# Attention row maxima: all score pairs copied to bf16 by ScalarE, none read from PSUM by VectorE

### Which function is being tuned?

```python
x = x + xattn(layernorm(x), ctx_768, Wq, bq, Wk, bk, Wv, bv, Wo, bo)   # the block of the change
x = x + fp4_ffn(layernorm(x), ...)
x = x + bit_attention_and_ffn(layernorm(x), ctx_768, ...)
x = x + experts(layernorm(x), ...)

# xattn
q = (query @ Wq + bq).reshape(B, Nq, H, D).transpose(0, 2, 1, 3)
k = (key_value @ Wk + bk).reshape(B, Nkv, H, D).transpose(0, 2, 1, 3)
v = (key_value @ Wv + bv).reshape(B, Nkv, H, D).transpose(0, 2, 1, 3)
attn = jnp.clip(jnp.einsum('bhqd,bhkd->bhqk', q, k) * scale, -CLAMP, CLAMP)
attn = jax.nn.softmax(attn, axis=-1)
x = jnp.einsum('bhqk,bhkd->bqhd', attn, v).reshape(B, Nq, Cq)
return x @ Wo + bo
```

### Which lines change?

All 32 pairs of a batch are copied by ACT to bf16; the direct maxima by DVE (12 a batch) and their semaphore go. DVE folds the copies in three parts of 12, 12 and 8 pairs. The folds inside the tiles start at tile 4 where they started at tile 6; the last part is at tiles 11 to 13, as it was. On ACT the third copy of a tile stands between the second copy and the next exponential. The renumbering of pairs goes, and the peaks, exponentials and clamps stay in their places.

```diff
-    moved = sb("moved", [P, 2 * (NT * PR // 3), 2, KV], BF16)
+    moved = sb("moved", [P, NT * PR, 2, KV], BF16)
...
-    FOLDS = ((0, 12), (12, N_MOVED))
-    FOLD_AT = {6: ((0, 0),), 7: ((0, 1),), 8: ((0, 2),), 9: ((0, 3),), 11: ((1, 0),), 12: ((1, 1), (1, 2)), 13: ((1, 3),)}
+    FOLDS = ((0, 12), (12, 24), (24, U))
+    FOLD_AT = {4: ((0, 0),), 5: ((0, 1),), 6: ((0, 2),), 7: ((0, 3),), 8: ((1, 0),), 9: ((1, 1),), 10: ((1, 2), (1, 3)), 11: ((2, 0),), 12: ((2, 1), (2, 2)), 13: ((2, 3),)}
...
             def peak(b, u, bank=None):
...
-                if u >= back and by_scalar(u - back):
-                    pe.wait_ge(peaks_moved, b * N_MOVED + turn_of(u - back) + 1)
-                elif u >= back:
-                    pe.wait_ge(peaks_read, b * N_READ + turn_of(u - back) + 1)
+                if u >= back:
+                    pe.wait_ge(peaks_moved, b * U + u - back + 1)
...
                     for u in searched(c) if following else ():
-                        if by_scalar(u):
-                            move(b + 1, u)
+                        move(b + 1, u)
...
-            def peak(b, u, bank=None):
-                v.wait_ge(peaks, b * U + u + 1)
-                if bank is None:
-                    bank = ps_p[:, u % 2, :]
-                nc.vector.tensor_reduce(top[:, unit(u), :], bank[:, 0:2 * KV].rearrange("p (h k) -> p h k", h=2),
-                                        AX.X, ALU.max).then_inc(peaks_read, 1)
...
                     nc.vector.scalar_tensor_tensor(probs[:, c % W, :], probs[:, c % W, :], 1.0, floor_bank(c, following), ALU.min, ALU.max).then_inc(probs_clamped, 1)
-                    for u in searched(c) if following else ():
-                        if not by_scalar(u):
-                            peak(b + 1, u)
...
-            for u in range(U):
-                if not by_scalar(u):
-                    peak(0, u, first_banks[u % len(first_banks)])
-                if u in (20, 23, 26, 29):
-                    fold(0, 0, (20, 23, 26, 29).index(u))
-            for k in range(len(folded) + 1):
-                fold(0, 1, k)
+            for part in range(len(FOLDS)):
+                for k in range(len(folded) + 1):
+                    fold(0, part, k)
```

More of the change, by code:

```diff
@@ L561, in attend @@
     w_in, dve, c_ready, o_whole = sem("w_in"), sem("dve"), sem("c_ready"), sem("o_whole")
-    peaks, peaks_read, peaks_moved = sem("peaks"), sem("peaks_read"), sem("peaks_moved")
+    peaks, peaks_moved = sem("peaks"), sem("peaks_moved")
     pos_done = sem("pos_done")
@@ L579, in attend @@
     OWN_ROWS = 6
-    N_MOVED = 2 * (U // PER_TILE)
-    N_READ = U - N_MOVED
-    FOLDS = ((0, 12), (12, N_MOVED))
-    FOLD_AT = {6: ((0, 0),), 7: ((0, 1),), 8: ((0, 2),), 9: ((0, 3),), 11: ((1, 0),), 12: ((1, 1), (1, 2)), 13: ((1, 3),)}
+    FOLDS = ((0, 12), (12, 24), (24, U))
+    FOLD_AT = {4: ((0, 0),), 5: ((0, 1),), 6: ((0, 2),), 7: ((0, 3),), 8: ((1, 0),), 9: ((1, 1),), 10: ((1, 2), (1, 3)), 11: ((2, 0),), 12: ((2, 1), (2, 2)), 13: ((2, 3),)}
     WIDTHS = (KV, 78, 40, 20)
@@ L594, in searched @@
         return range(PER_TILE * c, min(PER_TILE * (c + 1), U))
[L596 to L606, removed]
     W_TURNS = {1 + 3 * n: n for n in range(-(-len(W_BLOCKS) // 4))}
@@ L748, in peak @@
             def peak(b, u, bank=None):
-                t, pr = divmod(unit(u), PR)
+                t, pr = divmod(u, PR)
                 back = 2 if bank is None else len(first_banks)
@@ L791, in floor @@
                 if following and c == LAST:
-                    pe.wait_ge(peaks_read, (b + 2) * N_READ)
-                    pe.wait_ge(peaks_moved, (b + 2) * N_MOVED)
+                    pe.wait_ge(peaks_moved, (b + 2) * U)
                 g, j = tiles[c]
@@ L919, in move @@
                     bank = ps_p[:, u % 2, :]
-                nc.scalar.activation(moved[:, turn_of(u)].rearrange("p h k -> p (h k)"), bank[:, 0:2 * KV], ACT.Copy).then_inc(peaks_moved, 1)
+                nc.scalar.activation(moved[:, u].rearrange("p h k -> p (h k)"), bank[:, 0:2 * KV], ACT.Copy).then_inc(peaks_moved, 1)
             def turned_weights(n):
@@ L961, in _ @@
             for u in range(U):
-                if by_scalar(u):
-                    move(0, u, first_banks[u % len(first_banks)])
+                move(0, u, first_banks[u % len(first_banks)])
             act.wait_ge(c_ready, 1)
@@ L1002, in fold @@
                 if k == 0:
-                    v.wait_ge(peaks_moved, b * N_MOVED + hi)
+                    v.wait_ge(peaks_moved, b * U + hi)
                 settle()
@@ L1012, in negate @@
             def negate(b):
-                v.wait_ge(peaks_read, b * N_READ + N_READ)
                 settle()
@@ L1109, in _ @@
             with v.Fori(0, B - 2) as i:
-                ch.enter(i, 2 * (len(folded) + 1) + 2 + 1 + 2 * 3)
+                ch.enter(i, len(FOLDS) * (len(folded) + 1) + 2 + 1 + 2 * 3)
                 batch(i + 1, False, True)
```

### What does the profiler show before the change?

How to read it: one execution, slowest core, us unless ns; L and a number is a source line. 1 busy time by engine, 2 the same in 40 slices (tenths; PEclk the granted TensorE clock), 3 DMA queues, 4 the chain that set the end, 5 groups by cost and what they waited for, 6 DMA issues and landing times. The chain is left out here.

```text
span 630.0 us, 9101 instructions
## 1 busy us (share of the span) xinstructions
PE 460.9 (73%) x2559; PEld 302.2 (48%) x2559; DVE 416.1 (66%) x1011; ACT 239.1 (38%) x539; POOL 179.1 (28%) x211
## 2 busy tenths in 40 slices
PE   3357897979888656777512588634998899999991
PEld 1134222333324234554401455213755799999961
DVE  5777457684777758998788557579486445454435
ACT  1224355655655232332100356272221354545430
POOL 4355542011023411212330000004002677665320
PEclk9976679998999857987755589755599999999996
DMA  7587700000000000000000000001950111112024
GB/s 204 84 159 107 97 1 3 2 1 4 0 7 6 2 1 0 2 0 1 0 0 0 2 0 1 1 0 50 343 143 12 48 45 45 45 42 36 20 74 134
DMA packets 34742, 27.09 MB, mean 43 GB/s; under 512 B 11212, under 2 KB 30231, under 8 KB 34709
## 3 DMA queue, kind: packets, MB, share of 16 engines
q1 hardware_dynamic: 31957, 21.98, 15.3%
q0 software_dynamic: 2752, 4.73, 2.8%
HBM read 20.25 MB, written 6.70 MB: 43 GB/s over the span
## 5 line engine op out<-in xcount | busy, mean ns | idle before, releaser
L2183 DVE TENSOR_TENSOR experts_hT<-experts_sg,experts_ps_u 128x512 f32<-128x512 f32 x39 | 26.8, 688 | 56.9 <-ACT experts_sg L2017 56.9
L1946 PE MATMUL experts_ps_g<-experts_xT,experts_c 128*128 128x128 f32 x312 | 60.5, 276 | 2.9 <-DVE experts_c L2176 1.6
L1947 PE MATMUL experts_ps_u<-experts_xT,experts_c 128*128 128x128 f32 x312 | 60.3, 275 | 0.0
L1844 POOL DMA_INDIRECT experts_x_in<-normal_tokens,experts_x_at x39 | 38.0, 974 | 55.2 <-DVE experts_x_at L2170 43.6
L943 ACT ACTIVATE attend_probs<-attend_ps_s 128x512 f32<-128x512 f32 x80 | 46.2, 595 | 16.2 <-PE attend_ps_s L778 8.6
L1849 POOL DMA_INDIRECT outputs_by_rank<-experts_y_sb,experts_y_at x39 | 40.6, 1042 | 34.8 <-ACT experts_y_sb L2022 21.3
L1946 PEld LDWEIGHTS experts_ps_g<-experts_xT,experts_c 128*128 128x128 f32 x312 | 47.3, 192 | 3.4 <-issue 1.8
L1947 PEld LDWEIGHTS experts_ps_u<-experts_xT,experts_c 128*128 128x128 f32 x312 | 47.4, 192 | 0.0
L920 ACT ACTIVATE attend_moved<-attend_ps_p 128x308 bf16<-128x308 f32 x71 | 29.0, 427 | 43.7 <-PE attend_ps_p L757 43.3
L1957 PE MATMUL experts_ps_y<-experts_c,experts_hT 128*128 128x128 f32 x312 | 43.2, 281 | 0.0
L1063 DVE SCALAR_TENSOR_TENSOR attend_probs<-attend_probs,attend_ps_l 128x512 f32<-128x512 f32 x43 | 29.5, 686 | 18.3 <-PE attend_ps_l L796 16.9
(11 more groups left out here) (393 smaller groups left out, 1085.9 us busy)
## 6 DMA issues: line engine op xcount, KB each, us to landing
experts_w<-in_L_ffn_w_e SPq DMA_DIRECT2D x2, 2048.0 KB, 12.2
att_qs<-q_pieces SPq DMA_DIRECT2D x24, 128.0 KB, 7.4
experts_w<-in_L_ffn_w_e SPq DMA_DIRECT2D x8, 256.0 KB, 6.2
experts_back<-outputs_by_rank SPq DMA_DIRECT2D x8, 256.0 KB, 4.4
q_pieces<-project_qp SPq DMA_DIRECT2D x4, 384.0 KB, 6.3
all_x_res<-in_x SPq DMA_DIRECT2D x4, 256.0 KB, 3.1
normal_tokens<-experts_xn SPq DMA_DIRECT2D x4, 256.0 KB, 3.8
out<-all_x_res SPq DMA_DIRECT2D x4, 256.0 KB, 2.1
```

The source lines that it names most:

```text
L1844: nc.gpsimd.indirect_dma_start(x_in[:, r, :], None, x_d, bass.IndirectOffsetOnAxis(ap=x_at[:, s:s + 1], axis=0)).then_inc(tile_in[r], 16)
L1946: nc.tensor.matmul(ps_g[:, r % 2, c * P:(c + 1) * P], c1[:, k, c * P:(c + 1) * P], xT[:, k, :], start=True, stop=True)
L1947: last = nc.tensor.matmul(ps_u[:, r % 2, c * P:(c + 1) * P], c3[:, k, c * P:(c + 1) * P], xT[:, k, :], start=True, stop=True)
L2183: nc.vector.tensor_tensor(hT[:, r % R, :], sg[:, r % R, :], ps_u[:, r % 2, :], ALU.mult).then_inc(h_ready, 1)
```

### How fast was the old version?

| | before |
|---|---|
| time, median of three | 632.88 us |
| the profiled execution's own time | 631.85 us |
| its span | 630.0 us |
| busy in the span: PE, DVE, ACT | 460.9, 416.1, 239.1 us |
| search of batch 0, ahead of the tiles | 52.3 to about 65.4 us |
| first exponential of batch 0, 1, 2 | 71.78, 109.63, 145.38 us |

### What was expected?

The prediction took PE to set the pace inside the tiles, busy 19.77 of 22 us, with only its waits to win. It summed 632.88 + 1 + 0.3 - 1.4 = 632.8, with some DVE relief 632.5 us, range 628.5 to 637.

### Faster or slower?

Slower: a run takes 1.5% more time than it did.

The changed kernel takes 641.38 us (median of four, 638.69 to 644.14) against 631.92 us before (median of four, 630.35 to 633.5): a ratio of 1.0154, 95% interval 1.0113 to 1.0195, so 1.1% to 2.0% slower. The profiled execution took 642.12 us, its span is 640.3 us, and PE, DVE and ACT are busy 465.8, 407.7 and 252.6 us in it.

What follows compares the result with a forecast made beforehand.

Steps and rivals of the forecast that it cites:

- within 0.5%: Whole kernel: time within 0.5% of the kernel before, chance 0.45; faster by over 0.5% had 0.27, slower 0.28.
- the chain through ScalarE: Searched tiles: peak 0.30, copy 0.43, exponential 0.60, bank-freeing copy 0.43, about 1.7 us a tile at full clock.
- mostly fits: Searched tiles: the 1.7 us chain mostly fits into the 2.0 us that tiles take now.
- a win of 0.7 us: Batches 1 and 2: about 0.7 us won in each from PE's waits for maxima read by DVE.
- The 2.0 us a tile: Searched tiles before the change: 22 us for 11 tiles, those with values longer by PE's own work.
- The sum: Whole kernel: 632.88 + 1 + 0.3 - 1.4 = 632.8 us, with some DVE relief 632.5 us.
- The search of batch 0: Ahead of batch 0's exponentials: about level, 32 copies 0.32 us apart are 10.2 us, as long as now.
- forecast 0.3 us more: Prologue: loses 0.3 us.
- forecast to lose 1 us: Batch 0 at low clock: chain some 2.6 us against 2.3 us now, in three or four tiles, +1 us.
- DVE's relief: DVE per batch: 5.7 us of direct maxima taken off, a fold part of about 3 us added.
- The named way to slower: Tiles without values: ACT's strict order makes PE wait 0.3 us in each of 18, about 638 us; slower overall 0.28.

### Why was the prediction wrong?

It forecast 632.5 us, "within 0.5%" as likeliest, range 628.5 to 637. The kernel took 641.38 us against 631.92, 1.5% more.

**The main cause is one place in ScalarE's order.** In tile 2 of batches 1 and 2 ScalarE copies the sums of the batch before (the products with the values) out of PSUM, and PE transposes them right behind the third pair of scores that it computes for the search in that tile. The change put ScalarE's copy of that third pair ahead of the sums. ScalarE then has to wait for the pair and PE for ScalarE: its idle ahead of the transposes went from 0.8 to 2.8 us in all, in batch 1 one gap of 1.00 us, in which the clock fell to its low level for some 6 us. With the sums (and, in tile 7, the other such copy, the turned output) alone put back ahead of the third copy, and the rest of the change kept, the kernel took 633.85 us, so 7.5 of the 9.5 us came back. With a wait of this kind alone added to the kernel before, and no work, it took 639.66 us against 630.74, so 8.9 us for one wait, which was somewhat longer than the changed kernel's (PE's idle there is 3.4 us in all).

**The step that failed: the chain through ScalarE was followed to the next exponential only.** The prediction priced the chain of pair, copy, exponential and next copy at 1.7 us a tile and said it "mostly fits". For tiles with nothing else in them the price was about right: 1.71 us from the exponential of tile 6 to that of tile 7, 2.04 us for tile 1 with its second score matmul. But it had no term for the two other copies in that order, the sums and the turned output. PE waits for the sums on its own path, and putting the two copies back ahead won 7.5 us; PE's idle for the turned output had stayed at 0.7 us, so the sums carry it. The Trainium skill states in "TensorE: Matmul & The Clock Gate", section "Architectural detail: the array is 16× 32×32, not 1× 128×128", that ScalarE's queue is strict first in, first out; the trace agrees, with 0.71 us in which ScalarE stands before the third copy while the finished sums lie ready behind it.

**"Mostly fits" was too kind as well.** With the sums put back, batch 1 took 37.20 us against 35.75 before, both at full clock, where a win of 0.7 us was forecast. 1.0 us of it was lost in the first two tiles: tile 1 had taken 1.62 us and now took 2.03. The 2.0 us a tile that the chain was held against are a mean over the 11 searched tiles (21.9 us); the window from 104 to 126 us that was read for it holds only eight of them.

**The clock was taken as given.** The sum used full clock for batches 1 and 2. In batch 1 the granted clock went from 1.00 before to 0.92. With four matmuls put into the gap, whose result nobody uses, batch 1 kept full clock and took 38.45 us instead of 40.34, so about 1.9 us are the low clock. Against 37.20 us without the wait, 1.25 us are the wait itself. The last 1.45 us up to 35.75 us are what is left when the gap is gone. Batch 2 had a low stretch before the change already and lost 2.5 us at about the same granted clock, close to the 2.7 us that batch 1 lost at full clock with the gap filled. These are single executions. The same page of the Trainium skill, section "HAM oscillation — how this bites in real kernels", tells of a kernel in which PE waits 3 to 5 us for a transfer and then restarts at the low clock, again and again. By that a wait costs more than its length, and here it did, with transposes of 1.12 us instead of 0.65 right behind it, though the wait was only 1.00 us long.

**The other terms.** The search of batch 0 stayed level, 71.61 us to the first exponential against 71.78 (forecast 0.3 us more). Batch 0 was forecast to lose 1 us by the longer chain at the low clock. Its first four tiles, all at the low clock, did lose 1.85 us (11.78 against 9.93), but the rest of the batch won 2.3 us, at a granted clock of 0.89 against 0.80 from there to 95 us, so batch 0 took 37.43 us against 37.85; nothing parts the clock's share of that win. Batches 1 and 2 were forecast to win 0.7 us each from PE's waits for DVE's maxima. These waits, 4.3 us ahead of the search's pairs, are gone, but 2.7 us of waits for copies stand in their place. Tiles 11 to 19 of batch 1 won 0.9 us; that this is DVE's relief isn't shown.

**The named way to slower showed up and was not the main cause.** The prediction's rival, 638 us, was that ScalarE's order makes PE wait 0.3 us in each of 18 tiles. PE's idle that ended with an exponential did grow from 1.0 us to 5.6 us, in 18 waits (not all of them in the tiles it meant), and DVE's from 2.5 to 30.2 us. But in the kernel of 633.85 us 4.5 and 30.5 us of them were still there, and it was only 2.0 us slower than the kernel before. So this rival was worth about 2 us, net of what DVE's relief gave back, and its 638 us lay near the outcome for another reason.

**Not the number of copies or folds.** With all 32 copies and three fold parts the kernel took 633.85 us with the sums put back, and 635.19 us with the third copy behind the next exponential. The remaining 3.4 us of the second kernel come with a new gap of 0.90 us in tile 8 and a low clock behind it; the first is 2.0 us slower than the kernel before, with all copies and folds in it. What the copies cost by themselves wasn't measured apart.

**What stays open.** 3.8 of the 10.3 us of the profiled difference lie behind the attention, in unchanged instructions: one stretch of the next block takes 71.4 us against 66.5, at a granted clock of 0.80 against 0.82. From the last exponential to the end it is 420.9 us before, 424.6 us in the changed kernel, 424.3 us with the one wait added to the kernel before, and 418.5 us in the fastest execution with the sums put back. A slower attention isn't needed for it: with every exponential of the searched tiles waiting for the third pair, one execution ended its attention 4.7 us earlier than the kernel before and took 425.4 us from there. What sets this time isn't shown, so neither is how much of the 8.9 us for one wait is bound to it.

### What carries over to other kernels?

When work is put into the queue of an in-order engine, list everything that stands behind it there, small copies above all, and ask of each who waits for it. The largest new idle time in the profile (30 us, DVE for exponentials) stayed in a kernel only 2 us slower than before, and 2 us more idle time on the bounding engine, PE, with the low clock behind it, went with most of the loss; search for the waits of the engine that bounds the stretch, and for the clock right behind them. Instructions that a busy PE needs next belong ahead of those that need PE's latest result.

### What did the runs show of the hardware that was not expected?

The clock fell around waits of about 1 us: inside the 1.00 us gap of the changed kernel (PE busy 1.84 us of the 3 us from 114 to 117), within 0.5 us behind the 1.29 us of the added wait, and within 1 us behind the 0.90 us in tile 8 of the kernel with the third copy late. But the kernel before also has such a fall, at 152.0 us in batch 2, without a gap of that size and after PE had been busy without a stop from 151.08 us on; by window:

```profile
148.00:151.00 3.00, 2.36 (x11) 0.88 (x10) 1.89 (x4) 2.43 (x6) 0.09 (x1) 1.00 0.00 0
151.00:154.00 3.00, 3.00 (x13) 1.69 (x12) 0.97 (x3) 1.42 (x4) 0.00 (x0) 0.67 0.00 0
154.00:157.00 3.00, 3.00 (x10) 0.59 (x12) 1.66 (x3) 1.65 (x4) 0.00 (x0) 0.50 0.00 0
...
151.50:152.00 0.50, 0.50 (x3) 0.17 (x2) 0.00 (x0) 0.50 (x3) 0.00 (x0) 1.00 0.00 0
152.00:152.50 0.50, 0.50 (x3) 0.38 (x4) 0.12 (x1) 0.50 (x2) 0.00 (x0) 0.50 0.00 0
```

And executions of one kernel can differ widely: with the sums put back ahead of the third copy, ten runs spread over 9.4 us, the profiled one of 628.58 us at a mean granted clock of 0.847, the slowest of 637.96 us at 0.824.
